# Moving the second group's q and k products into the opening of a transformer-layer kernel

### What is the reference?

```python
def layer(x, adj):                       # x (64, 128, 384), adj (64, 128, 128)
    q, k, v = (split_heads(x @ w + b) for w, b in ((wq, bq), (wk, bk), (wv, bv)))
    scores = einsum('bhqd,bhkd->bhqk', q, k) * 48 ** -0.5 + adj[:, None]
    ctx = merge_heads(einsum('bhij,bhjd->bhid', softmax(scores), v))
    x1 = rmsnorm(x + ctx @ wo + bo, alpha1, gamma1)
    ff = silu(x1 @ w1 + b1) @ w2 + b2
    return rmsnorm(x1 + ff, alpha2, gamma2)

out = layernorm(x + layer(x, adj))
```

### What was edited?

The second group's x is loaded in three pieces, as the first group's is, into a buffer (`x_gamma2`) that is used later for something else. Its q and k products run by contraction piece as well, between those of the first group (`first` and `second` in TensorE's order), and the products on zeros between the halves of the first piece are gone. Two of the six 256-column results now share a bank of PSUM, and ScalarE takes them out when both are done. The first piece of weights is split in halves by VectorE. All orders are new: one v product now stands ahead of the first group's scores in place of two, the second group's first scores come right behind the first group's first transposes, and the loads are asked for in another order. In the orders below only the first lines are shown.

```diff
 SYNC_ORDER = """
-    adj.0:0 wo.0:0 xT.1:0 rows.0:0 ident.0:0 heads.0:0-1 wo.0:2 xT.2:0 wo.0:1 w1.0:1 w1.0:0 w1.0:2 adj.1:0 heads.1:0-1
-    x1.0:0 ctx.0:0-1 xT.3:0 w2.0:1-2 ctx.0:2-3 rows.0:1 w2.0:0 adj.2:0 heads.2:0-1 ctx.1:0-1 x1.1:0 ctx.1:2-3
...
+    w1.0:2 adj.0:0 ident.0:0 wo.0:1 heads.0:0-1 xT.2:0 wo.0:2 rows.0:0 heads.1:0 wo.0:0 heads.1:1 w1.0:1 w1.0:0
+    adj.1:0 x1.0:0 w2.0:1 ctx.0:0-1 xT.3:0 w2.0:0 w2.0:2 ctx.0:2-3 rows.0:1 heads.2:0 adj.2:0 heads.2:1 ctx.1:0
...
 TENSOR_ORDER = """
-    v.0:0-1@0,1 qk.1:0@2 scores.0:0-1@3,4,5,6 v.1:0@7 qk.1:1-3@2,3,4 probsT.0:0@2,3 qk.1:4-5@4,0 qk.2:0@3
-    context.0:0@1 qk.2:1-3@2,5,4 probsT.0:1@6,0 scores.1:0-1@3,2,1,5 context.0:1@0 qk.2:4@6 attention_out.0:0@3
-    v.1:1@2 probsT.1:0@4,6 v.2:0-1@7,0 qk.2:5@4 context.1:0@2 attention_out.0:1@6 qk.3:0-3@1,5,4,3 probsT.1:1@6,1
...
+    first.0:0@0,1 second.1:0@2,3 second.1:1@4 first.0:1@5 first.0:2-3 second.1:2 v.0:0@6 second.1:3
+    scores.0:0-1@7,0,1,5 v.0:1@2 v.1:0-1@3,7 probsT.0:0@4,0 scores.1:0@6,2 v.2:0@4 qk.2:0@1 context.0:0@5
+    probsT.0:1@0,1 qk.2:1-2@5,6 context.0:1@0 qk.2:3@1 attention_out.0:0@2 scores.1:1@5,3 probsT.1:0@6,7 v.2:1@1
+    qk.2:4-5@6,0 context.1:0@5 attention_out.0:1@3 qk.3:0-5@7,2,3,6,0,7 x1T.0:0-1@2,3 scores.2:0@6,0 probsT.1:1@7,2
+    up.0:0-6@3,5,6,0,3,2,5 attention_out.1:0@6 context.1:1@7 scores.2:1@0,3 up.0:7-8@4,2 probsT.2:0@5,7 down.0:0@4
...
 SCALAR_ORDER = """
-    qk.0:0-5 qk.1:0 exp.0:0-3 qk.1:1-2 w_hi.0:1 qk.1:3 w_hi.0:4 probsT.0:0 qk.1:4-5 w_hi.0:2 exp.0:4-7 ctxT_hi.0:0
-    qk.2:0-2 w_hi.0:3 probsT.0:1 w_hi.0:5 exp.1:0-3 qk.2:3-4 ctxT_hi.0:1 probsT.1:0 w_hi.0:8 exp.1:4-7 qk.2:5
...
+    qk.0:0-5 w_hi.0:5 qk.1:0-5 w_hi.0:1 exp.0:0-3 w_hi.0:2 probsT.0:0 exp.0:4-7 qk.2:0 ctxT_hi.0:0 w_hi.0:3 probsT.0:1
+    w_hi.0:4 exp.1:0 qk.2:1 exp.1:1-3 qk.2:2-3 ctxT_hi.0:1 probsT.1:0 w_hi.0:6 exp.1:4-7 ctxT_hi.1:0 squares1.0:0-1
+    qk.2:4-5 qk.3:0 w_hi.0:8 qk.3:1-5 x1T_hi.0:0-1 silu.0:0-2 probsT.1:1 silu.0:3-4 exp.2:0-3 silu.0:5 ctxT_hi.1:1
...
 VECTOR_ORDER = """
-    xT_split.1:0 add_adj.0:0 max.0:0 add_adj.0:1 max.0:1 xT_split.2:0 norm.0:0-1 v.0:0 w_hi.0:0 probsT.0:0 v.0:1
-    add_adj.0:2-3 max.0:2-3 w_lo.0:4 norm.0:2-3 ctxT_lo.0:0 w_lo.0:2 probsT.0:1 add_adj.1:0-1 max.1:0-1 w_lo.0:3
...
+    w_lo.0:5 add_adj.0:0 max.0:0 add_adj.0:1 max.0:1 xT_split.2:0 norm.0:0-1 v.0:0-1 add_adj.0:2 max.0:2 add_adj.0:3
+    max.0:3 probsT.0:0 w_lo.0:2 norm.0:2-3 w_hi.0:0 ctxT_lo.0:0 add_adj.1:0 probsT.0:1 add_adj.1:1 max.1:0-1 w_lo.0:4
+    v.1:0 norm.1:0 v.1:1 norm.1:1 w_hi.0:7 ctxT_lo.0:1 add_adj.1:2-3 probsT.1:0 max.1:2-3 w_lo.0:6 xT_split.3:0
...
+        FIRST_PAIRS = ((0, 1), (2,), (), ())
...
-            for n in range(QK):
-                take(n, "qk", 0, n)
             for name, g, n, banks in in_order(TENSOR_ORDER):
+                if name in ("first", "second"):
+                    for pair, place in zip(FIRST_PAIRS[n], banks):
+                        take(place, "qk", g, 2 * pair + 1)
+                        bank_of["qk", g, 2 * pair] = place
+                    continue
...
+        def qk_bank(g, n):
+
+            half = n % 2 if g < 2 else 0
+            return bank("qk", g, n)[:, half * NT : (half + 1) * NT]
+
+        def first_xT(g):
+
+            return (xT[:, :, :], x_gamma2[:, :, :].rearrange("p t n -> p (t n)").rearrange("p (k n) -> p k n", k=KD))[g]
 
...
             def load_xT(g, _):
 
-                if g == 1:
-                    sp.wait_ge(first_xT_split.sem, KD)
+                if g == 2:
+                    sp.wait_ge(first_xT_split[0].sem, KD)
                 else:
-                    sp.wait_ge(xT_split.sem, xT_split.at(g - 2, 1))
+                    sp.wait_ge(xT_split.sem, xT_split.at(g - 3, 1))
                 sp.dma_start(xT[:, :, :], group(xT_d, g, k=KD)).then_inc(xT_in.sem, 16)
...
                 if g > 0:
                     sp.wait_ge(z_done.sem, z_done.at(g - 1, TILES))
+                else:
+                    sp.wait_ge(first_xT_split[1].sem, KD)
                 sp.dma_start(x_gamma2[:, :, :], group(x_d, g, k=TILES)).then_inc(x_gamma2_in.sem, 16)
...
-            def load_first_xT(k):
-                sp.dma_start(xT[:, k, :], group(xT_d, 0, k=KD)[:, k, :]).then_inc(first_xT_in[k].sem, 16)
+            def load_first_xT(g, k):
+                sp.dma_start(first_xT(g)[:, k, :], group(xT_d, g, k=KD)[:, k, :]).then_inc(first_xT_in[g][k].sem, 16)
 
             sp.dma_start(stage[:, 0, 0:D], watt_d[0:P, 0:D]).then_inc(first_qk_in[0].sem, 16)
-            load_first_xT(0)
+            load_first_xT(0, 0)
+            load_first_xT(1, 0)
             sp.dma_start(stage[:, 0, D : 2 * D], watt_d[0:P, D : 2 * D]).then_inc(first_qk_in[1].sem, 16)
             for k in range(1, KD):
                 sp.dma_start(stage[:, k, 0 : 2 * D], watt_d[k * P : (k + 1) * P, 0 : 2 * D]).then_inc(qk_in[k].sem, 16)
-                load_first_xT(k)
+                load_first_xT(0, k)
             sp.dma_start(cols[:, :], cols_d).then_inc(cols_in.sem, 16)
+            for k in range(1, KD):
+                load_first_xT(1, k)
             for k in range(KD):
                 sp.dma_start(stage[:, k, 2 * D : 3 * D], watt_d[k * P : (k + 1) * P, 2 * D : 3 * D]).then_inc(v_in[k].sem, 16)
...
-            def first_qk():
-
-                for k in range(KD):
-                    for m, (a, b) in enumerate(HI_LO):
-                        if m == 0:
-                            pe.wait_ge(hi_done["qk", k].sem, 1)
-                            pe.wait_ge(first_xT_hi_done.sem, k + 1)
-                        if m == 1:
-                            pe.wait_ge(first_xT_split.sem, k + 1)
-                        if m == 2:
-                            pe.wait_ge(lo_done["qk", k].sem, 1)
-                        for n in range(QK):
-                            if k == 0 and m == 0 and n == QK // 2:
-                                keep_busy(5)
-                                pe.wait_ge(hi_done["qk", 0].sem, 2)
-                            done = nc.tensor.matmul(
-                                bank("qk", 0, n)[:, 0:NT], (w_hi, w_lo)[a][:, k, tokens(n)], (xT_hi, xT_lo)[b][:, k, :],
-                                start=k == 0 and m == 0, stop=k == KD - 1 and m == 2,
-                            )
-                            if k == KD - 1 and m == 2:
-                                done.then_inc(qk_done.sem, 1)
+            def first_qk(g, part):
+
+                k = max(0, part - 1)
+                if part > 1:
+                    blocks, nth_hi, nth_lo = range(QK), 1, 1
+                else:
+                    blocks, nth_hi, nth_lo = range(part * QK // 2, (part + 1) * QK // 2), part + 1, part + 1
+                for m, (a, b) in enumerate(HI_LO):
+                    if m == 0:
+                        pe.wait_ge(hi_done["qk", k].sem, nth_hi)
+                        pe.wait_ge(first_xT_hi_done[g].sem, k + 1)
+                    if m == 1:
+                        pe.wait_ge(first_xT_split[g].sem, k + 1)
+                    if m == 2:
+                        pe.wait_ge(lo_done["qk", k].sem, nth_lo)
+                    for n in blocks:
+                        opens = k == 0 and m == 0 and n % 2 == 0
+                        if opens:
+                            free_bank("qk", g, n + 1)
+                        right = (xT_parts(g)[b])[:, k, :]
+                        done = nc.tensor.matmul(
+                            qk_bank(g, n), (w_hi, w_lo)[a][:, k, tokens(n)], right,
+                            start=opens, stop=k == KD - 1 and m == 2 and n % 2 == 1,
+                        )
+                        if k == KD - 1 and m == 2:
+                            done.then_inc(qk_done.sem, 1)
 
...
             keep_busy(WARM_UP)
-            first_qk()
...
             def evacuate_qk(g, n):
 
-                act.wait_ge(qk_done.sem, qk_done.at(g, n + 1))
+                act.wait_ge(qk_done.sem, qk_done.at(g, (n | 1) + 1 if g < 2 else n + 1))
...
-            def split_first_xT(k):
-                dve.wait_ge(first_xT_in[k].sem, 16)
-                nc.vector.tensor_copy(xT_hi[:, k, :], xT[:, k, :]).then_inc(first_xT_hi_done.sem, 1)
-                dve.wait_ge(first_xT_hi_done.sem, k + 1)
-                nc.vector.tensor_tensor(xT_lo[:, k, :], xT[:, k, :], plain(xT_hi[:, k, :]), ALU.subtract).then_inc(first_xT_split.sem, 1)
+            def split_first_xT(g, k):
+                hi, lo = xT_parts(g)
+                dve.wait_ge(first_xT_in[g][k].sem, 16)
+                nc.vector.tensor_copy(hi[:, k, :], first_xT(g)[:, k, :]).then_inc(first_xT_hi_done[g].sem, 1)
+                dve.wait_ge(first_xT_hi_done[g].sem, k + 1)
+                nc.vector.tensor_tensor(lo[:, k, :], first_xT(g)[:, k, :], plain(hi[:, k, :]), ALU.subtract).then_inc(first_xT_split[g].sem, 1)
+
+            def split_first_lo(half):
+                at = slice(half * D, (half + 1) * D)
+                dve.wait_ge(hi_done["qk", 0].sem, half + 1)
```

(108 more changed lines are left out.)

8 lines of the change are left out of this document (2 added, 6 removed).

### What does the profiler show before the change?

One profiled execution on the slowest core, in us unless ns is written; L12 is line 12 of the kernel. 1 busy time (PEld: TensorE's weight loads), 2 busy tenths in 40 slices (PEclk: granted clock), 3 DMA queues, 4 the chain that ended last, 5 costly groups with the idle time before them and its releaser, 6 DMA issues.

```text
span 198.0 us, 3965 instructions; the slowest of 8 cores (195.3 to 198.0 us)
## 1 busy us (share of the span) xinstructions
PE 186.3 (94%) x1450; PEld 180.5 (91%) x1450; DVE 147.9 (75%) x320; ACT 109.6 (55%) x319; POOL 75.6 (38%) x84
## 2 busy tenths in 40 slices
...
## 3 DMA queue, kind: packets, MB, share of 16 engines
...
## 4 chain that ended last, share of the span: by engine, by line
PE 81%; DMA 7%; DVE 3%; ACT 2%; SPq 2%; POOL 2%; issue 1%; POOLq 0%; ACTq 0%
PE psum L474 67%; PE psum L594 4%; DMA stage<-watt_in 4%; PE psum L581 3%; PE psum L571 3%; DMA xT<-xT_in 3%; PE psum L523 2%; PE psum L617 1%; ACT qkT L689 1%; POOL hT_lo L1037 1%; SPq L401 1%; DVE probs L868 1%; DVE xT_lo L798 0%; DVE y L970 0%; ACT w_hi L675 0%
## 5 line engine op out<-in xcount | busy, mean ns | idle before, releaser
L1037 POOL TENSOR_TENSOR hT_lo<-hT,hT_hi 128x256 fp32r<-128x256 f32 x36 | 29.8, 837 | 43.1 <-DVE hT_hi L914 43.1
L474 PE MATMUL psum<-x1T_hi,w_hi 128*128 128x256 f32 x162 | 45.9, 284 | 0.0
L474 PE MATMUL psum<-x1T_lo,w_hi 128*128 128x256 f32 x162 | 45.3, 280 | 0.0
L474 PE MATMUL psum<-x1T_hi,w_lo 128*128 128x256 f32 x162 | 45.3, 280 | 0.0
L743 ACT ACTIVATE half_z<-psum,cols_scaled 128x256 f32<-128x256 f32 x48 | 22.5, 469 | 24.7 <-PE psum L474 11.7
L906 DVE SCALAR_TENSOR_TENSOR hT<-hT,half_z 128x256 f32<-128x256 f32 x48 | 24.5, 523 | 11.7 <-ACT hT L747 11.2
L474 PE MATMUL psum<-w_hi,hT_hi 128*128 128x384 f32 x96 | 32.8, 342 | 0.4 <-POOL hT_lo L1037 0.4
L474 PE MATMUL psum<-w_hi,hT_lo 128*128 128x384 f32 x96 | 32.3, 337 | 0.0
L474 PE MATMUL psum<-w_lo,hT_hi 128*128 128x384 f32 x96 | 32.3, 337 | 0.0
L474 PEld LDWEIGHTS psum<-x1T_hi,w_hi 128*128 128x128 f32 x162 | 30.4, 188 | 0.5 <-issue 0.3
L474 PEld LDWEIGHTS psum<-x1T_hi,w_lo 128*128 128x128 f32 x162 | 30.5, 188 | 0.0
...
## 6 DMA issues: line engine op xcount, KB each, us to landing
...
```

Source lines behind the costliest of these rows:

```text
L474: done = nc.tensor.matmul(out, left[a](step), right[b](step), start=first and n == 0 and m == 0, stop=last and n == len(steps) - 1 and m == 2,
L1037: nc.gpsimd.tensor_tensor(hT_lo[:, f, :], hT[:, f % RING, :], plain(hT_hi[:, f, :]), ALU.subtract).then_inc(hT_lo_by_pool.sem, 1)
```

### How fast was the old version?

| | before |
|---|---|
| time, median of 3 runs | 200.04 us (199.77 to 200.28) |
| time of the profiled execution | 199.85 us |
| its span (slowest core) | 198.0 us |
| TensorE busy | 186.3 us (94%) |
| VectorE busy | 147.9 us (75%) |
| ScalarE busy | 109.6 us (55%) |
| GpSimd busy | 75.6 us (38%) |
| chain that ended last, TensorE's share | 81% |
| first scores begin | 19.39 us |
| third group's x lands (end of its DMA in the chain) | 24.75 us |

### What was predicted before the run?

TensorE, busy for 94% of the span, was taken to bound the kernel. The opening's 1.4 us (2.9 - 0.5 - 1.0) plus 0.6 us ahead of the first transposes gave 2.0 us, or 198.0 us, range 196.2 to 200.4 us.

### Did it help?

The edit cost 0.87% of the run time.

The changed kernel took 202.07 us (201.36 to 204.14), the kernel before 200.09 us: a ratio of 1.0087, 95% interval 1.0052 to 1.0122. It is slower, where 198.0 us was forecast. The ratios leave out executions in which one die is over 1% longer than the other at a lower granted clock, or the time over 1.5% above the fastest of the same kernel. Of the changed kernel's six executions that leaves two, but the loss is in all six: the cores of the first die had a mean clock of 0.95 to 0.98, those of the second 0.98 to 0.99.

What follows compares the result with a forecast made beforehand.

Steps and rivals of the forecast that it cites:

- the price of a product: TensorE's opening: the second group's 54 moved q and k products cost 0.12 us each, 0.72 us for six.
- the ten products on zeros: TensorE's opening: ten warm-up products taking 1.28 us, counted as loss to recover when removed.
- The gain in the opening: TensorE's opening: 2.9 us of lost time less 0.5 us and 1.0 us, a gain of 1.4 us.
- 2.9 us of products on zeros and waits: Opening: 1.28 us of warm-up products plus waits of 1.02 and 0.58 us for weights, the loss to recover.
- 0.5 us for later loads: Opening loads: the second group's first 128 KB of x, at 246 GB/s, delays all later pieces by 0.5 us.
- 1.0 us of waits that remain: Opening: 18 second-group products ready before the second weights take 2.1 us, leaving about 1.0 us of waits.
- The 6.4 us: Opening: time of the second group's 54 q and k products moved there; only what fills lost time shortens the run.
- A further 0.6 us: Before the first transposes of probabilities: third group's x, asked for behind less, recovers 0.6 of 0.85 us idle.
- The slower outcome that the prediction allowed for: 50 to 60 us: later first scores, softmax uncovered, TensorE idles 3.5 us, 201.5 us; slower by over 0.3%: chance 0.15.

### Why was the prediction wrong?

**The step that failed.** The prediction, 198.0 us, carried the price of a product, 0.12 us for 256 columns at a clock of 1.00, from the kernel before into the changed one. It took the ten products on zeros for plain lost time that real products may fill. In the profiled execution the granted clock of the first die then fell to 0.81, on the slowest core for 15 us from 17 us on and for 15 us again from 114 us on; in all six executions this die's cores had a mean clock of 0.95 to 0.98, against 0.988 or more in the profiled execution of the kernel before. A 384-column product cost 0.197 us there in place of 0.173 us; over 30 us that is 3.0 to 3.6 us. **This is the main cause of the outcome, 202.07 against 200.09 us.** The second die, whose clock fell for some 6 us only, lost less: the median of its cores rose by 1.0 us (196.5 to 197.5 us), that of the first die by 2.1 us (197.1 to 199.2 us). And run again on a chip that need not be the same, in the executions where its clock held, the changed kernel took 0.9965 of the time before (0.9932 to 0.9999).

**Why the clock fell.** That real products in an opening can do this is shown on the kernel before. With its old orders and loads it took 218.0 us and fell to 0.81 from 10 us on, on all cores or on a whole die in each of four executions, once 26 products on real data filled the zeros' place and the waits of its opening. Unaltered on that chip, it had two cores at 0.85 to 0.86 in 6 of 38 executions. With the same 26 products on a tile of zeros, on a second chip, it took 201.35 us, and every core kept a clock of 0.988 or more in six of six; on that second chip 11 real products in place of the ten on zeros made two or four cores fall to 0.85 in two of three executions. So it was what TensorE multiplied in the opening, not how little it rested. The Trainium skill, "TensorE: Matmul & The Clock Gate", section "Seeing it yourself" in Part 1, names a peak-current limiter that takes a die to 13/16 of the clock once three of its cores run dense matmuls, and says that all-zero operands do not trip it. The traces agree on the level (0.81) and on zeros against real data. They differ on dense work as such: the kernel before kept TensorE busy nearly without a gap from 15 to 190 us on eight cores at 1.00 in its profiled execution. By the measurement, 26 real products in the opening were enough to change that. They differ on the whole die too: in 7 of 46 executions of the kernel before, two cores alone sat at 0.85 to 0.86.

**What stays open.** That the changed kernel's own fall comes from its opening is argued from these runs on the kernel before and not shown; on the changed kernel itself, zeros in the first piece of the second group's x (one fall in 10 executions, four in 12 without) point the same way without settling it. The ten products on zeros put back into it left two falls in 10. Why a fall lasted 15 us on one chip and 160 us on another, why a second one came at 114 us, and whether the earlier loads had a part in the changed kernel, no run tells.

**The gain in the opening was there.** 1.4 us were forecast: 2.9 us of products on zeros and waits, less 0.5 us for later loads and 1.0 us of waits that remain. At full clock (with zeros for the second group's x, slowest core) one wait of 0.98 us for weights remained, and the first scores began at 21.21 us, 1.82 us later than before, with 45 more products of 256 columns and 9 fewer of 384 done by then: 45 x 0.12 - 9 x 0.173 = 3.8 us of work, a gain of 2.0 us. By the same count the eight cores gained 1.1 to 2.7 us, 1.8 us in the mean. (The 6.4 us that the prediction put on all 54 moved products are 6.5 us, a number that its sum does not use.)

**Most of it was given back to new waits.** A further 0.6 us was forecast from the 0.85 us wait ahead of the first transposes, because the third group's x was to land earlier. In that same run VectorE took up this x without a wait for it, and the 0.85 us are gone. Yet TensorE's last product began at 190.13 us, against 190.87 us before, so 0.7 us were left of 2.0 on the slowest core, and 0.1 us of 1.8 in the mean of the eight. TensorE's waits in that run, on its slowest core (what waited for what: us in total, times, longest):

```profile
PE psum L493 <- DMA ctxT<-ctxT: 1.2, 1, 1.2
PE psum L525 <- DVE probs L1008: 1.1, 1, 1.1
PE psum L547 <- ACT w_hi L700: 1.0, 1, 1.0
PE psum L493 <- DVE ctxT L908: 0.4, 1, 0.4
PE psum L597 <- DVE v L861: 0.3, 1, 0.3
```

The lines with VectorE's probs and with the weights belong to the start and the opening. Besides the 0.85 us, 0.4 us late in the kernel are gone; but 1.2 us for a moved piece of the context, 0.4 us for a bank that the context's split frees and 0.3 us for a bank that the first group's v frees are new. That is 0.65 us of the 1.3 us given back; the rest was not traced. The chain that ended last, in order of time (start, us), tells of the longest:

```profile
35.83 0.65 SPq L428
36.48 0.04 issue
36.52 5.21 DMA ctxT<-ctxT
```

From 30 to 45 us, two such moves of 48 KB took 2.2 us in the median in the kernel before and 4.6 us here, this one 5.2 us; the new order asks for 768 KB of w2 just ahead of them. That the w2 load delays it is read from the order of the loads; no run undid it.

**The slower outcome that the prediction allowed for** was put at 201.5 us, close to the measured time, but by another way: TensorE idle for 3.5 us from 50 to 60 us because VectorE's softmax comes late. The first scores did come later, by 1.4 us on the slowest core, yet TensorE idles no more than 0.4 us from 50 to 60 us. The number was near, the mechanism was not the one.
